# A fused transformer stretch on one core: context subtraction on VectorE, centring on ScalarE, and a new order of the vector work between the blocks of the FP4 feed-forward

## What was changed

- The subtraction that ends the rounding of a context piece moves from GpSimd to VectorE, and all pieces use one pair of buffers. Pieces are spread anew: 0, 1 and 2 in the down stretches of blocks 0, 1 and 2, and 3 to 7 in block 3 (before: 0 and 1 in blocks 1 and 2, the rest in block 3).
- The centring behind each residual sum moves from GpSimd to ScalarE, as an absolute value with a bias.
- The low parts of the next block move from GpSimd to VectorE. GpSimd keeps the roots and the two parts of the hidden tiles.
- In the down stretch of blocks 0 to 2 VectorE finishes tile 0 and normalises tile 2 before it adds up the sums and sets the threshold. Its rounding of weights is spread between the other operations. The scale of the context is found in block 0.
- Stage 1: the gather of tile 2 is issued before the first root, the first word loads wait for gather 1 and not gather 0, VectorE normalises tile 0 before it splits part 2 of the context and makes the low part of tile 1 before the loop, and five spare matmuls run ahead of the first product.

```diff
--- before.py
+++ after.py
@@ -71,19 +71,19 @@
 SLOTS2 = 5
 EARLY_SUMS = 4
 SUM_AFTER = (1, 3, 5, 7)
-LIMITS = (4, 11, 14)
+LIMITS = (8, 11, 14)
 LIMIT_AT = 6
 LARGEST_AT = (0, 3, 5, 6, 7, 8, 9, 10)
 ROUNDS_BELOW = (5, 5, 5)
 BELOW_AT = ((), (5, 7, 9), (5, 7, 9), (1, 3, 5))
-QUANTISED = (((), ()), ((), (0,)), ((), (1,)), ((2, 3), (4, 5, 6, 7)))
-EXPONENT_AT = ((), (), (), (7, 9))
+QUANTISED = (((), (0,)), ((), (1,)), ((), (2,)), ((3, 4), (5, 6, 7)))
+EXPONENT_AT = ((), (), (), (7, 10))
 RING = 4
 XOUTS = 3
 
 
 
-SPARE_1, SPARE_2, SPARE_MAX, SPARE_CONTEXT, SPARE_TILES, SPARE_LAST = 10, 18, 10, (8, 8), (8, 9), 6
+SPARE_Z, SPARE_1, SPARE_2, SPARE_MAX, SPARE_CONTEXT, SPARE_TILES, SPARE_LAST = 5, 10, 18, 10, (8, 8), (8, 9), 6
 SORT_COUNTS = 10
 SORT_PLACES = 36
 
@@ -262,7 +262,7 @@
                 sp.dma_start(chunk_scale[:, b, :], scales[first - GU:first - GU + size].partition_broadcast(P))\
                     .then_inc(word_in[b], 16)
 
-        sp.wait_ge(gathered[0], 16)
+        sp.wait_ge(gathered[1], 16)
         sp.dma_start(scale_in[:], gu_scales).then_inc(scales_in, 16)
         for c in range(RING):
             load_words(c)
@@ -327,8 +327,8 @@
         pool.wait_ge(sorted_, 1)
         gather(0)
         gather(1)
+        gather(2)
         guess(0)
-        gather(2)
         gather(3)
 
         def low_words(c):
@@ -473,6 +473,7 @@
             if (s := slot_of(i, 0)) is not None:
                 z_expert = expert_of(s)
                 if s == 0:
+                    keep_busy(pe, ps_y[0][:], core.ident_f16[:], at_row[:, 0:KT, :].rearrange("p c r -> p (c r)"), SPARE_Z)
                     pe.wait_ge(c_lo_done, E)
                 pe.wait_ge(xt_done, s + 1)
                 if s > 1:
@@ -650,12 +651,13 @@
         split_context(0)
         split_context(1)
         statistics(0)
+        normalise(0)
         split_context(2)
-        normalise(0)
         low_part(0)
         statistics(1)
         split_context(3)
         normalise(1)
+        low_part(1)
         for i in STEPS[2:]:
             if (s := slot_of(i, 0)) is not None:
                 hidden(s)
@@ -666,7 +668,7 @@
                 shift_and_mask(c)
             if (s := slot_of(i, 0)) is not None:
                 low_hidden(s)
-            if (s := slot_of(i, 2)) is not None:
+            if (s := slot_of(i, 2)) is not None and i > -1:
                 low_part(s)
             if c is not None and i == -1:
                 shift_and_mask(c)
@@ -751,15 +753,14 @@
     diag = sb("s2_diag", [P, P], F32)
     w_half = sb("s2_w_half", [P, 2], F32)
     scaled_magic = sb("s2_scaled_magic", [P, 2, PIECE], F32)
-    free_tiles = xt[:, BLOCKS % 2].rearrange("p a k t -> p (a k t)").bitcast(F32)
-    context_buffers = [(scaled_magic[:, 0, :], scaled_magic[:, 1, :]), (free_tiles[:, 0:PIECE], free_tiles[:, PIECE:2 * PIECE])]
+    scaled, magic = scaled_magic[:, 0, :], scaled_magic[:, 1, :]
     slots = [core.stage[:, MAT // 2 + i * PIECE:MAT // 2 + (i + 1) * PIECE] for i in range(SLOTS2 - 1)] + [last_slot[:]]
 
     ps_gu = scope.enter_context(nc.psum_tensor("s2_ps_gu", [P, BANKS, 2, BLOCK], F32))
     ps_g, ps_u = ps_gu[:, :, 0, :], ps_gu[:, :, 1, :]
     ps_t = scope.enter_context(nc.psum_tensor("s2_ps_t", [P, 2, 2, KT, P], F16))
     ps_y = [ps_g[:, BANKS - 1, :], ps_u[:, BANKS - 1, :]]
-    ps_limit = ps_u[:, 1, 0:P]
+    ps_limit, ps_lanes = ps_u[:, 1, 0:P], ps_u[:, 1, P:2 * P]
 
     def first_bank(t):
 
@@ -793,9 +794,11 @@
         if b < BLOCKS - 1:
             LOADS += [("quantise", CONTEXT, p) for p in QUANTISED[b][0]]
             LOADS += [("sum", b, p) for p in range(EARLY_SUMS, PIECES)]
-        LOADS += [("quantise", CONTEXT, p) for p in QUANTISED[b][1]]
+        LOADS += [("quantise", CONTEXT, p) for p in QUANTISED[b][1]] if b > 0 else []
         if b < BLOCKS - 1:
-            LOADS += [("round", b, p) for p in range(2)]
+            LOADS += [("round", b, p) for p in range(1)]
+            LOADS += [("quantise", CONTEXT, p) for p in QUANTISED[b][1]] if b == 0 else []
+            LOADS += [("round", b, 1)]
             for p in range(2, ROUNDS_BELOW[b]):
                 LOADS += [("sum", b + 1, p - 2)] if b < BLOCKS - 2 and p - 2 < EARLY_SUMS else []
                 LOADS += [("round", b, p)]
@@ -873,10 +876,6 @@
     x2_step = sem("x2_step")
     block = scope.enter_context(nc.Block())
 
-    def scaled_and_magic(p):
-
-        return context_buffers[p % 2 if p in QUANTISED[BLOCKS - 1][0] + QUANTISED[BLOCKS - 1][1] else 0]
-
     def quantised(p):
 
         return core.stage[:, 0:MAT // 2].bitcast(BF16)[:, p * PIECE:(p + 1) * PIECE]
@@ -907,13 +906,6 @@
             pool.wait_ge(ve_done, i + 1)
             pool.tensor_tensor(rs_guess[:, tiles], var_eps[:, tiles], core.neg_half[:, tiles], ALU.pow).then_inc(guess_done, 1)
 
-        def low(b, t):
-            n = BT * (b + 1) + t
-            pool.wait_ge(xh_done, n + 1)
-            if t > 1:
-                pool.wait_ge(xt_mm, n - 1)
-            pool.tensor_tensor(xl[:, t % 2, :], xn[:, t % 2, :], xh[:, t % 2, :], ALU.subtract).then_inc(xl_done, 1)
-
         def hidden(b, f):
             n = F2 * b + f
             pool.wait_ge(h_done, n + 1)
@@ -939,11 +931,6 @@
             tiles = slice(BT * b, BT * (b + 1))
             pool_rsqrt(core, pool, x2_step, b, core.x2_mean_var[:, tiles, 1], x2_ve[:], x2_guess[:], x2_work[:],
                        core.x2_rs[:, tiles], BT)
-
-        def context(p):
-            scaled, magic = scaled_and_magic(p)
-            pool.wait_ge(quant, 3 * p + 3)
-            pool.tensor_tensor(quantised(p), scaled, magic, ALU.subtract).then_inc(piece_quantised, 1)
 
         guess(0, FIRST_HALF)
         guess(1, SECOND_HALF)
@@ -967,28 +954,20 @@
                 hidden(b, f)
                 if b > 0 and f == 1:
                     deviations(b - 1)
-                if f - 1 in EXPONENT_AT[b]:
-                    context(QUANTISED[b][0][EXPONENT_AT[b].index(f - 1)])
-            if not last:
-                low(b, 0)
-                low(b, 1)
-            if last:
-                context(QUANTISED[b][1][0])
             for t in range(BT - 1):
                 rms(BT * b + t)
-                if last:
-                    context(QUANTISED[b][1][t + 1])
-                centre(BT * b + t)
-                if not last and t < 2:
-                    low(b, t + 2)
-                if not last:
-                    for p in QUANTISED[b][1][t:t + 1]:
-                        context(p)
         rms(NT - 1)
         deviations(BLOCKS - 1)
 
     @block.scalar
     def _(act):
+        def centre(n):
+            act.wait_ge(out_var_done, n + 1)
+            if n > 0:
+                act.wait_ge(reach_done, n)
+            act.activation(centred[:], core.resid[:, n, :], ACT.Abs, scale=-1.0, bias=core.x2_mean_var[:, n, 0:1])\
+                .then_inc(centred_done, 1)
+
         def high(b, t):
             n = BT * (b + 1) + t
             act.wait_ge(xn_done, n + 1)
@@ -1063,8 +1042,10 @@
                 if b == 0 and k == KT - 1 and f in SUM_AFTER:
                     sum_part(b, SUM_AFTER.index(f))
             if last:
-                for t in range(BT):
+                for t in range(BT - 1):
                     square(b, t)
+                    centre(BT * b + t)
+                square(b, BT - 1)
                 continue
             high(b, 0)
             high(b, 1)
@@ -1073,11 +1054,13 @@
             square(b, 0)
             evacuate(b, 0)
             high(b, 2)
+            centre(BT * b)
             if b < BLOCKS - 2:
                 sum_part(b + 1, 0)
             square(b, 1)
             evacuate(b, 1)
             high(b, 3)
+            centre(BT * b + 1)
             if b < BLOCKS - 2:
                 sum_part(b + 1, 1)
             square(b, 2)
@@ -1085,6 +1068,7 @@
             if b < BLOCKS - 2:
                 sum_part(b + 1, 2)
             evacuate(b, 3)
+            centre(BT * b + 2)
             if b < BLOCKS - 2:
                 sum_part(b + 1, 3)
 
@@ -1177,10 +1161,6 @@
                     down(b, 0, 0, 2)
                 if (f, k) == (F2 - 1, 2):
                     down(b, 0, 2, 4)
-                if b == 1 and (f, k) == (2, 3):
-                    pe.wait_ge(diag_done, 1)
-                    pe.matmul(ps_t[:, 0, 0].rearrange("p k t -> p (k t)").bitcast(F32)[:, 0:P], core.ones[:], diag[:],
-                              start=True, stop=True).then_inc(limit_mm, 1)
             down(b, 0, 4, F2)
             if last:
                 down(b, 1, 0, F2)
@@ -1188,6 +1168,9 @@
                 down(b, 3, 0, F2)
             else:
                 transposes(b, 0)
+                if b == 0:
+                    pe.wait_ge(diag_done, 1)
+                    pe.matmul(ps_lanes, core.ones[:], diag[:], start=True, stop=True).then_inc(limit_mm, 1)
                 down(b, 1, 0, LIMIT_AT)
                 pe.wait_ge(all_abs_done, b + 1)
```

(83 more changed lines are left out.)

## What the kernel has to compute

```
x = x + tanh(g_xattn[0]) * expert_mlp(layernorm(x), token_ids, ctx)          # stage 1
x = x + tanh(g_ffn[0])   * fp4_ffn(layernorm(x), packed, scales)             # stage 2
x = x + tanh(g_xattn[1]) * fp8_matmul(layernorm(x), ctx)                     # stage 3
x = x + tanh(g_ffn[1])   * ternary_ffn(layernorm(x), w_gate, w_up, w_down)   # stage 4

def fp4_ffn(x):                  # hidden width 1408
    h = silu(x @ w_gate.T) * (x @ w_up.T)
    y = h @ w_down.T
    return y / sqrt(mean(y * y, axis=-1) + 1e-6)

def fp8_quant_dequant(x):        # of the whole of x, and of the whole context
    scale = 448 / max(max(abs(x)), 1e-12)
    return fp8_e4m3(clip(x * scale, -448, 448)) / scale

def quant_weight(w):             # the ternary weights of stage 4
    scale = mean(abs(w)) + 1e-5
    return clip(round(w / scale), -1, 1), scale
```

## Baseline

| | us |
|---|---|
| median of 3 runs | 769.46 (768.16 to 769.58) |
| the profiled execution: its time | 769.39 |
| the profiled execution: its span | 767.6 |
| busy in the span: TensorE matmul / VectorE / ScalarE / GpSimd | 648.1 / 608.4 / 481.0 / 425.9 |
| matmuls of the down products waiting for the residual sum of VectorE | 14.7 |
| weight loads of the transposes of the next block waiting for GpSimd's low part, 250 to 540 us | 10.1 |
| GpSimd waiting for the mean square of VectorE, 250 to 540 us | 40.0 |

### Its profile

How to read it: one execution, slowest core, us unless ns; L and a number is a source line. 1 busy time by engine, 2 the same in 40 slices (tenths; PEclk the granted TensorE clock), 3 DMA queues, 4 the chain that set the end, 5 groups by cost and what they waited for, 6 DMA issues and landing times. The chain is left out here.

```text
span 767.6 us, 11576 instructions
## 1 busy us (share of the span) xinstructions
PE 648.1 (84%) x3397; PEld 299.9 (39%) x3443; DVE 608.4 (79%) x1054; ACT 481.0 (63%) x728; POOL 425.9 (55%) x513
## 2 busy tenths in 40 slices
PE   0599999837998799879997899656899999999997
PEld 0245555413334344433443344222344444444443
DVE  7688888626785779687778789984899999999874
ACT  5278877704975578456862485003587887878873
POOL 2556676413553356454655378553467778677640
PEclk9999999977999999999999999887999999999999
DMA  6655975138855411542034211001000000000001
GB/s 248 151 154 167 278 211 131 56 103 251 208 170 187 164 56 32 180 156 100 28 97 150 84 55 55 1 0 55 1 15 15 28 14 14 27 14 27 15 14 42
DMA packets 23654, 72.05 MB, mean 94 GB/s; under 512 B 3000, under 2 KB 4024, under 8 KB 22968
## 3 DMA queue, kind: packets, MB, share of 16 engines
q1 hardware_dynamic: 18712, 57.32, 23.9%
q0 software_dynamic: 4896, 14.16, 6.7%
HBM read 62.29 MB, written 9.18 MB: 93 GB/s over the span
## 5 line engine op out<-in xcount | busy, mean ns | idle before, releaser
L1113 PE MATMUL s_ps_gu<-s_xt,gu 128*128 128x512 f16 x352 | 137.6, 391 | 10.2 <-DVE s_ps_gu L1242 8.9
L1114 PE MATMUL s_ps_gu<-s_xt,gu 128*128 128x512 f16 x352 | 136.9, 389 | 0.0
L1154 PE MATMUL s_ps_gu<-down_hi,s_hh 128*128 128x512 bf16 x168 | 65.0, 387 | 16.1 <-DVE resid L1349 14.7
L1242 DVE TENSOR_TENSOR s_ps_gu<-s_ps_gu,gu_ratio 128x1024 f32<-128x1024 f32 x44 | 54.1, 1230 | 27.9 <-PE s_ps_gu L1114 27.8
L1007 ACT ACTIVATE s_ps_gu<-s_ps_gu,gu_ratio 128x512 f32<-128x512 f32 x88 | 58.1, 660 | 28.3 <-PE s_ps_gu L1114 28.2
L922 POOL CAST s_hh<-s_h 128x512 bf16<-128x512 f32 x44 | 39.8, 904 | 50.8 <-DVE s_h L1250 50.7
L1780 PE MATMUL s_ps_g<-tern,s_xqt 128*128 128x512 fp8e4 x256 | 66.5, 383 | 1.0 <-ACT s_xqt L1696 0.9
L1155 PE MATMUL s_ps_gu<-down_lo,s_hh 128*128 128x512 bf16 x173 | 66.9, 387 | 0.4
L1156 PE MATMUL s_ps_gu<-down_hi,s_hl 128*128 128x512 bf16 x172 | 66.6, 387 | 0.2
L1780 PE MATMUL s_ps_u<-tern,s_xqt 128*128 128x512 fp8e4 x256 | 66.5, 383 | 0.0
L1113 PEld LDWEIGHTS s_ps_gu<-s_xt,gu 128*128 128x128 bf16 x352 | 34.9, 99 | 75.5 <-ACT s_ps_gu L1012 16.4
(11 more groups left out here) (289 smaller groups left out, 1597.5 us busy)
## 6 DMA issues: line engine op xcount, KB each, us to landing
stage<-staged SPq DMA_DIRECT2D x52, 512.0 KB, 4.1
s_last_slot<-staged SPq DMA_DIRECT2D x12, 512.0 KB, 4.1
tern<-packed SPq DMA_DIRECT2D x11, 512.0 KB
stage<-ctx_t SPq DMA_DIRECT2D x4, 1024.0 KB, 10.0
out<-resid SPq DMA_DIRECT2D x16, 256.0 KB, 2.0
resid<-x SPq DMA_DIRECT2D x3, 1024.0 KB, 11.5
resid<-rows_after_experts POOLq DMA_DIRECT2D x3, 1024.0 KB, 13.8
tern<-packed SPq DMA_DIRECT2D x8, 352.0 KB
```

The lines of the kernel that those rows point to most:

```text
L1113: pe.matmul(bank, core.gu[:, cols], x_hi, start=(k == 0), stop=False, skip_group_check=True)
L1114: return pe.matmul(bank, core.gu[:, cols], x_lo, start=False, stop=True, skip_group_check=True)
L1154: pe.matmul(ps_y[t % 2], h_hi, core.down_hi[:, cols], start=(f == 0), stop=False)
L1242: dve.tensor_tensor(ps_gu[:, f % BANKS], ps_gu[:, f % BANKS], ratio, ALU.mult).then_inc(scaled_by_dve, 1)
```

## Timing with the edit

Run time went down by 0.9%.

| | before | after |
|---|---|---|
| median, us | 769.12 (768.16 to 769.58) | 761.78 (761.24 to 763.60) |
| ratio | | 0.991, 95% interval 0.989 to 0.993 |
| span of the profiled execution, us | 767.6 | 761.9 |

What follows compares the result with a forecast made beforehand. VectorE was taken to bound the down stretches, sharing time with GpSimd's subtraction in block 3. 769.5 - 9 (block 3) + 2.7 (blocks 0 to 2) - 2.5 (stage 1) = 760.7, rounded down to 760.0 us, range 754.0 to 767.5.

Steps and rivals of the forecast that it cites:

- the start of stage 1: Stage 1: the wait for the third gather goes and the second product starts about 2.5 us earlier; 2.5 us off.
- the first residual sum: Block 3: the first residual sum comes about 5.4 us earlier than its 491.58 us.
- a period of 8 us a tile: Block 3: each token tile takes about 8 us against 9.05, with two such periods counted.
- 9 us in all: Block 3: earlier first residual sum, two shorter periods and a shorter end give 9 us back.
- Half clock behind the stand: Block 3: after TensorE's 5.97 us stand, eight matmuls 0.43 us apart, usually 0.215, cost another 1.7 us.
- The stand at the sum: Block 0: the sum of absolute values moves to about 246.9 us, TensorE stands some 6 us, mostly hidden.
- the waits that were named: TensorE's later waits for VectorE's rescaling, 2.92 us after block 0 and 1.23 after block 1, hide most of the stand.
- The case against: Blocks 0 to 2: unhidden stands, 5 us plus 1.7 of half clock each, cost 20 us: 777 us; slower 0.11.
- The loss over blocks 0 to 2: Block 0 becomes 1.7 us longer and blocks 1 and 2 0.5 each: 2.7 us lost.
- GpSimd's lighter load: Whole kernel: the sum of 760.7 us is rounded down a little for it, to 760.0.

## Review

### Why the prediction was right, and where its steps were off

**The main cause.** The kernel became 7.3 us faster (769.1 to 761.8 us), and the largest part of that comes from taking the subtraction of the context pieces off GpSimd. With that alone the kernel before took 763.3 us, 5.6 less; with it put back into the changed kernel, 772.1 us, 10.4 more. GpSimd needed 2.34 us for a subtraction for which VectorE needs 1.22, and while it ran, VectorE was held. In block 3 a one-column operation on the path to the residual sum lasted 2.08 us instead of 0.22, to the end of the subtraction, in each of three tiles; ahead of the first of these sums two 128x1024 operations lasted 2.72 us instead of 0.69; and in blocks 1 and 2 an operation that rounds ternary weights lasted 3.18 us instead of 1.28, and TensorE stood 2.3 us behind it. Moved to VectorE, the subtraction adds 1.2 us of work for each piece, and all of these are back at their short durations. In the changed kernel it also fills the time in which VectorE waits for GpSimd's root.

The Trainium skill, "SBUF — State Buffer", section "Who interferes with whom", has a VectorE instruction with two SBUF inputs contend with a GpSimd instruction that reads SBUF, and whoever comes first keep the ports for its whole instruction. The trace agrees for the subtraction and the one-column operation: in the kernel with the subtraction put back GpSimd's operation runs from 491.39 to 493.73 us and the 128x1 operation from 491.47 to 493.75.

**The second cause** is the start of stage 1. The prediction held that VectorE's wait of 3.15 us for the third gather would go and that the second product would start 2.5 us earlier, and took 2.5 us off the time. The wait went, and the products of the second tile started 2.9 us earlier (35.45 in place of 38.39). With the whole of the old stage 1 in the changed kernel it took 765.0 us, 3.2 more than 761.8: right, and a little more than forecast. That it is the earlier gather, and not the earlier low part, the later word loads or the spare matmuls, was not tried by itself. The two profiled executions, before and after, would have said 1.8; by the same mark kernels with the same stage 1 lie up to 1.5 us apart.

**Block 3: the mechanism held, the size was too large, and only 4.2 of the 7.7 us were the subtraction's.** The prediction had the first residual sum 5.4 us earlier, a period of 8 us a tile in place of 9.05, and 9 us in all. The period came out at 8.01 us. The sum, though, came at 487.01 in place of 491.58 us, with block 3 begun at the same moment in both traces (461.94 and 461.85): 4.6 us earlier. In the kernel before:

```profile
491.58 0.75 DVE L1349 SCALAR_TENSOR_TENSOR resid<-s_ps_gu,s_single,resid 128x512 f32<-128x512 f32 x1
```

One part of the missing time shows in the rows: the contention goes both ways. GpSimd's root, which takes 0.54 us alone, lasted 1.51 beside VectorE's subtraction, and VectorE stood 0.43 us for it behind its 1.22 us, in each of three tiles. I had let the root hide entirely behind the subtraction. Block 3 gave 7.7 us (54.9 to 47.2): 4.6 at the first sum, 2.1 in two periods, and 1.0 in the end, where the forecast leaves 1.5. The prediction gave no other reason for the 9 us than the subtraction. Moved alone, it brought the first sum 3.1 us nearer to the start of the block and made the block 4.2 us shorter; the other 3.4 us came with the other parts of the change, one piece less in this block among them, and these lost as much elsewhere (below).

**Half clock behind the stand.** Behind the stand of 5.97 us in block 3 the prediction had eight matmuls at half the clock, 0.43 us apart where 0.215 is usual, and counted 1.7 us for them. Behind the stand of 1.87 us that is left, the first matmul takes 0.39 us, and the granted clock of the block is 0.99 against 0.90. What was won there was partly lost elsewhere: the new stand of 5.81 us in block 0 has nine matmuls about 0.43 us apart behind it, and the granted clock of blocks 0 to 2 is 0.96, 0.96 and 0.95 against 0.98 in all three. The length of the stand alone does not tell: behind a stand of 2.52 us seven matmuls came about 0.43 us apart in the kernel with the subtraction alone moved, and none in the one that had the new stage 1 as well.

**The stand at the sum was hidden, though not behind the waits that were named.** The sum of the absolute values of a weight moved behind the finish of tile 0. The prediction expected TensorE to stand some 6 us for it in block 0 and held most of that for hidden, since TensorE waited later anyway for VectorE's rescaling, 2.92 us behind block 0 and 1.23 behind block 1; the stands measured 5.81, 3.47 and 3.39 us in blocks 0 to 2. (TensorE had begun that matmul at 240.55 us in the kernel before, and not at 240.9 as the prediction reads.) With the sum and the threshold back in front, these stands go and the kernel takes 762.2 us, no less than 761.8. The case against, 20 us for stands that are not hidden, did not come true. In block 0 TensorE then stands 5.09 us for the second residual sum instead: VectorE's queue, with a context piece of about 4.6 us in it, sets the pace there. In blocks 1 and 2 stands of 1.6 us for the residual sum and of 2.0 and 2.7 us for ScalarE take the place of the ones at the sum. A stand of over 1 us for the rescaling is in neither of the two kernels. The loss over blocks 0 to 2 was forecast at 2.7 us (1.7, 0.5 and 0.5) and came out at 1.9 (2.4, 0.6 and -1.1). Two kinds of stand in it were not foreseen: 2.92 and 2.98 us at the first transposes of blocks 1 and 2, whose low part VectorE makes only after a context operation that waits for its load, and 1.58 us in block 1's first products, where ScalarE's scaling sits behind the centring of the tile before; with the centring back on GpSimd this one is gone.

**What the prediction did not see: the rest of the change brought no gain that could be measured.** It priced the change as a whole. The subtraction and stage 1 by themselves gave 760.6 us, as good as the whole change with 761.8. New spread of the pieces, low parts on VectorE, centring on ScalarE and new order take 3.4 us out of block 3 and put 4.5 into blocks 0 to 2. The centring alone does the same: put back on GpSimd it makes block 3 2.3 us longer and blocks 0 to 2 3.0 shorter in sum, and the kernel takes 761.2 us. Differences of about one us between these kernels are within what their runs scatter (759.6 to 763.2 and 761.2 to 763.6 us): no gain of the rest shows, and that it costs something is not shown either.

**The time.** 760.0 us were forecast and 761.8 measured. In the two profiled executions block 3 gained 1.3 us less than forecast, blocks 0 to 2 lost 0.8 less, and the stretch up to block 0 gained 0.7 less, so the errors cancel in part. The 0.7 us taken off for GpSimd's lighter load had no row behind it, and no run shows it. In the profiled execution stages 3 and 4, which the change does not touch, took 1.9 us more than before; 25 us of it, begun 4.4 us behind the last mark in both, had a granted clock of 0.77 against 0.82. The other executions of this kernel had spans of 759.5 to 760.4 us and not 761.9, so little of this is in the median.

### What to carry to other kernels

When an operation of one column lasts 2 us in a trace, look for what GpSimd runs at that moment. The busy share of GpSimd does not tell; what counts is whether its long operations fall on steps of VectorE that something waits for. Moving such an operation to the busier engine can be a gain: here VectorE did it in half the time (1.22 for 2.34 us) and was held no longer. Before a stand of TensorE is given a price, ask what the queue of the engine behind it would do next: three stands of 12.7 us in sum could be taken out here, and the kernel was no faster (762.2 for 761.8 us). And where a change has many parts, try the two that have a row in the trace alone.

### What the runs showed of the hardware

An operation of VectorE that ran beside one of GpSimd was slowed in two ways. Both stand in VectorE's and GpSimd's timeline of block 3 of the kernel before:

```profile
483.79 2.79 POOL L946 TENSOR_TENSOR stage<-s_scaled_magic 128x1024 bf16<-128x1024 f32 x1 [2.61 <-DVE s_scaled_magic L1329]
...
484.41 2.72 DVE L1321 TENSOR_SCALAR s_xt<-s_xt 128x1024 int32<-128x1024 int32 x1
...
493.38 2.14 POOL L934 TENSOR_SCALAR s_centred<-resid,x_mean_var 128x512 f32<-128x512 f32 x1 [1.84 <-DVE x_mean_var L1353]
...
493.99 1.06 DVE L1321 TENSOR_SCALAR s_scaled_magic<-s_scaled_magic 128x1024 int32<-128x1024 int32 x1
```

The same operation of VectorE, 0.69 us alone, lasted 2.72 us beside the subtraction and ended 0.55 us after it (487.13 and 486.58): it was held for most of the subtraction. Beside the centring it lasted 1.06 us and ended at 495.05, before the centring did at 495.52: it was slowed, and not held to the end. The Trainium skill, "SBUF — State Buffer", section "Who interferes with whom", counts `tensor_scalar` among the instructions with which VectorE can take the ports that it shares with GpSimd, and has whoever issues second fully blocked. The first case agrees, the second does not, and there the measurement decides.
